# The two norms before the feed-forward part run beside the attention of later batches, and the tail is put in another order

### Which function is being tuned?

```python
# x (4, 1024, 128); 16 heads of 64; HIDDEN 384
attn = softmax(q @ k.T * 64 ** -0.5)              # per batch and head
y = (attn @ v) @ w_proj + b_proj + x
y = layernorm(y, eps=1e-6) * ln_gamma + ln_beta    # first norm
x1 = layernorm(x + y, eps=1e-5)                    # second norm
h = silu(x1 @ w_gate.T) * (x1 @ w_up.T)            # weights scaled by 1/127
out = layernorm(x1 + h @ w_down.T, eps=1e-5)       # third norm
```

### Which lines change?

The first and second norm of batches 0, 1 and 2 are made while pairs of the next batch run. Counted from the pair in which a batch's last projection is added, pair 0 has the first statistics (VectorE), pair 1 the small vectors (GpSimd) and the first application (ScalarE), pair 2 the product with gamma, pair 3 the addition of x, pair 4 the second statistics (all VectorE), and pair 5 the second small vectors (GpSimd) and the second application (ScalarE). VectorE's and ScalarE's parts stand at step 8 of a pair. All is done in place in `y_tok`; the small vectors of both halves of a batch are made in one go. Only batch 3 (groups 6 and 7) has these norms in the tail. The last pair has none of them and turns group 0 itself; the sums of the last pair are split inside it, and the tail's order on all four engines is new.

```diff
         late = ps[:, 4 * 512:6 * 512]
+        beside = ps[:, 6 * 512:8 * 512]
...
             return couple_ps[(m + 1 + (m >= MAXB)) % 2]
+        PREPARE_FROM = PB + 1
+        PREPARED = B - 1
+        def prepare_step(p):
+            at = p.number - PREPARE_FROM
+            if 0 <= at < PREPARED * PB:
+                return at // PB, at % PB
+            return None, None
...
             def pair(p, behind, last):
-                g0, g1 = Pair(pool, 0, 0), Pair(pool, 0, 1)
                 heads = slice(0, 1) if last else slice(0, 2)
-                if last:
-                    rstd_of(g0, 0, True)
+                batch, step = prepare_step(p)
                 for c in range(2):
                     tot = prob_sum[p.parity][:, c, heads, :]
                     for kt in range(1, KT):
@@ -469,57 +469,51 @@
                             pool.wait_ge(summed, p.times(2 * ADDS, done - 1))
                             a = tot
                         pool.tensor_tensor(tot, a, probs[:, kt, heads, :], ALU.add).then_inc(summed, 1)
-                        if last and done == 1:
-                            rstd_of(g1, 0, True)
-                        if last and done == 7:
-                            add_x(g0)
-                        if last and done == 8:
-                            add_x(g1)
-                        if last and done == 10:
-                            rstd_of(g0, 1, False)
-                if last:
-                    rstd_of(g1, 1, False)
...
-                pool.wait_ge(eps_added[k], g.times(1, 1))
-                pool.tensor_tensor(rstd[k][s][:, :], rstd[k][s][:, :], minus_half[:, :], ALU.pow)\
+                        if done == 2 and step in (1, 5):
+                            rstd_of(2 * batch, 2, step // 5)
+            def rstd_of(g, count, k):
+                both = slice(g % 2, g % 2 + count)
+                mean, var = mean_var[k][:, both, :, 0], mean_var[k][:, both, :, 1]
+                n = g + count if k == 2 else g // 2 + 1
+                pool.wait_ge(norm_stats[k], g + count)
+                pool.tensor_tensor(rstd[k][:, both, :], var, eps_tile[k][:, both, :], ALU.add).then_inc(eps_added[k], 1)
+                pool.tensor_tensor(shift[k][:, both, :], zeros[:, both, :], mean, ALU.subtract)\
+                    .then_inc(mean_negated[k], 1)
+                pool.wait_ge(eps_added[k], n)
+                pool.tensor_tensor(rstd[k][:, both, :], rstd[k][:, both, :], minus_half[:, both, :], ALU.pow)\
                     .then_inc(rstd_done[k], 1)
-                if shifted:
-                    pool.wait_ge(mean_negated[k], g.times(1, 1))
-                    pool.wait_ge(rstd_done[k], g.times(1, 1))
-                    pool.tensor_tensor(shift[k][s][:, :], shift[k][s][:, :], rstd[k][s][:, :], ALU.mult)\
-                        .then_inc(shift_done[k], 1)
+                pool.wait_ge(mean_negated[k], n)
+                pool.wait_ge(rstd_done[k], n)
...
+            def groups():
+                for g in range(GROUPS + 1):
+                    if g == 2:
+                        rstd_of(GROUPS - 2, 2, 0)
+                    if g == 3:
+                        add_x(GROUPS - 2)
+                        add_x(GROUPS - 1)
+                    if g == 4:
+                        rstd_of(GROUPS - 2, 2, 1)
+                    if g >= 1:
+                        rstd_of(g - 1, 1, 2)
...
                     if step == 8 and last:
-                        first_norm(Pair(act, 0, 0))
-                        first_norm(Pair(act, 0, 1))
+                        turn_kept(0)
+                    if step == 8 and prepared == 1:
+                        apply(2 * batch, 0)
+                        apply(2 * batch + 1, 0)
+                    if step == 8 and prepared == 5:
+                        apply(2 * batch, 1)
+                        apply(2 * batch + 1, 1)
                     if step == 8:
                         keep_o(p, 0, behind < 2)
...
-                    turn_kept(Pair(act, 0, 0))
+                    split_sum(p, 0, True)
+                    split_sum(p, 1, True)
                 keep_o(p, 1, False)
...
+            def apply(g, k):
+                cols = slice(g * GROUP, (g + 1) * GROUP)
+                dst = split_tiles(out_buf[g % 2] if k == 2 else y_tok[:, cols])
+                src = split_tiles(r2_buf[g % 2] if k == 2 else y_tok[:, cols])
+                if k == 2:
+                    act.wait_ge(shift_done[2], g + 1)
+                    act.wait_ge(out_free[g % 2], 16 + 16 * (g // 2))
+                else:
+                    act.wait_ge(shift_done[k], g // 2 + 1)
                 for t in range(GT):
-                    last = act.activation(dst[:, t, :], src[:, t, :], ACT.Identity, bias=shift[k][s][:, t:t + 1],
-                                          scale=rstd[k][s][:, t:t + 1])
-                last.then_inc(done, 1)
...
-            def group(g, has):
-                if has(0):
+            def groups():
+                for g in range(GROUPS):
                     silu(g, 0)
-                if g.number == 1:
-                    split_sum(end, 0, True)
-                    split_sum(end, 1, True)
-                if g.number == 2:
-                    keep_sum(end, late, False)
-                if has(2):
-                    first_norm(g.step(2))
-                if has(0):
+                    if g == 0:
+                        keep_sum(Pair(act, 0, LAST), last_spread, False)
+                    if g + 1 < GROUPS:
+                        turn_kept(g + 1)
+                    if g >= 2:
+                        apply(g - 2, 2)
+                    if g == 3:
+                        apply(GROUPS - 2, 0)
+                        apply(GROUPS - 1, 0)
+                    if g == 4:
+                        apply(GROUPS - 2, 1)
+                    if g == 5:
+                        apply(GROUPS - 1, 1)
                     silu(g, 1)
-                if has(1):
-                    turn_kept(g.step(1))
-                if has(0):
                     silu(g, 2)
-                if has(-1):
-                    third_norm(g.step(-1))
+                apply(GROUPS - 2, 2)
+                apply(GROUPS - 1, 2)
             over_pairs(act, pair, lambda p: pair(p, 2, True))
-            end = Pair(act, LAST // 2, LAST % 2)
-            over_groups(act, group)
...
                     if step == SPREAD_AT and behind:
                         ring_free(p, "SPREAD", absent)
...
             def turn(g):
-                pe.wait_ge(x1_ready, g.times(1, 1))
-                if not g.begin:
-                    pe.wait_ge(x1_t_kept, g.times(1))
+                pe.wait_ge(x1_ready, g + 1)
+                if g:
+                    pe.wait_ge(x1_t_kept, g)
+                else:
+                    pe.wait_ge(m_rows, PAIRS)
                 for t in range(GT):
-                    mm = pe.transpose(turn_ps[:, t * 128:(t + 1) * 128], x1_buf[g.number % 3][:, t * D:(t + 1) * D],
-                                      ident[:, :])
+                    tile = (g * GT + t) * D
+                    mm = pe.transpose(turn_ps[:, t * 128:(t + 1) * 128], y_tok[:, tile:tile + D], ident[:, :])
                 mm.then_inc(x1_turned, 1)
...
-            def group(g, has):
-                if has(0):
+            def groups():
+                gate_up(0, 0)
+                spread_sum(end, last_spread)
+                project_o(end.step(-1), beside)
+                gate_up(0, 1)
+                pe.wait_ge(y_added, LAST)
+                turn(1)
+                pe.wait_ge(o_kept, 2 * PAIRS)
+                pe.wait_ge(sum_kept, PAIRS)
+                gate_up(0, 2)
+                for g in range(1, GROUPS):
                     gate_up(g, 0)
-                if g.number == 2:
-                    pe.wait_ge(h_ready, g.times(HB))
-                    spread_sum(end, late)
-                if g.number == 4:
-                    pe.wait_ge(h_ready, g.times(HB))
-                    project_o(end, late)
-                if has(-1):
-                    down(g.step(-1))
-                if has(0):
+                    if g + 1 < GROUPS:
+                        turn(g + 1)
+                    down(g - 1)
+                    if g == 2:
+                        project_o(end, late)
                     gate_up(g, 1)
-                if has(1):
-                    turn(g.step(1))
-                if g.number == 0:
-                    pe.wait_ge(o_kept, 2 * PAIRS)
-                    pe.wait_ge(y_added, LAST)
-                if g.number == 2:
-                    pe.wait_ge(sum_kept, PAIRS)
-                if g.number == 4:
-                    pe.wait_ge(y_added, PAIRS)
-                if has(0):
+                    if g == 2:
+                        pe.wait_ge(y_added, PAIRS)
                     gate_up(g, 2)
+                down(GROUPS - 1)
...
                         split_sum(q, 1)
+                    if m == 8 and prepared == 0:
```

(186 more changed lines are left out.)

89 lines of the change are left out of this document (29 added, 60 removed).

### What did one profiled run look like?

The page is one execution under the profiler, slowest core; times in us unless marked ns, Lnnn a source line. Parts: engine busy times, 40 slices in busy tenths (PEclk is TensorE's granted clock), DMA queues, the critical chain, the costliest instruction groups (busy, mean ns, idle before and its releaser), DMA issues.

```text
span 1370.1 us, 23825 instructions
## 1 busy us (share of the span) xinstructions
PE 1307.0 (95%) x9481; PEld 563.5 (41%) x9481; DVE 1032.9 (75%) x1048; ACT 801.0 (58%) x911; POOL 1200.4 (88%) x566
## 2 busy tenths in 40 slices
PE   4799999999999999999999999999999999998786
PEld 2234434444444443444444444334444444432454
DVE  5867777777787777777778777777777877776674
ACT  3355566655565556665566655666656665556354
POOL 6299999999999999999999999999999999999563
PEclk9799999999999999999999999999999999999899
DMA  4000000000000000010000000010000000000011
GB/s 151 7 9 25 25 25 23 19 25 24 24 25 25 25 25 25 21 36 10 24 25 25 25 25 25 25 40 17 9 25 24 25 25 25 19 19 16 3 40 39
DMA packets 45037, 35.80 MB, mean 26 GB/s; under 512 B 22400, under 2 KB 39936, under 8 KB 44928
## 3 DMA queue, kind: packets, MB, share of 16 engines
q1 hardware_dynamic: 43120, 31.94, 8.4%
q10 hardware_dynamic: 1808, 2.36, 0.5%
HBM read 23.33 MB, written 2.36 MB: 19 GB/s over the span
## 4 chain that ended last, share of the span: by engine, by line
PE 85%; POOL 6%; DVE 4%; ACT 1%; DMA 1%; issue 1%; SPq 0%; POOLq 0%; ACTq 0%; DVEq 0%
PE ps L821 31%; PE ps L799 22%; PE ps L779 8%; PE ps L804 7%; PE ps L733 6%; PE ps L840 4%; POOL prob_sum L471 4%; PE ps L740 3%; PE ps L926 2%; DVE tile_max L1003 1%; PE ps L832 1%; POOL rstd L493 1%; PE ps L935 1%; DMA sum_t<-row_sum 1%; DMA x_tok<-in_L_attn_x_dram 1%
## 5 line engine op out<-in xcount | busy, mean ns | idle before, releaser
L471 POOL TENSOR_TENSOR prob_sum<-prob_sum,probs 128x1024 f32<-128x1024 f32 (+1 forms) x384 | 970.3, 2527 | 55.0 <-POOL prob_sum L471 0.5
L1003 DVE TENSOR_REDUCE tile_max<-ps 128x2 f32<-128x1024 f32 x512 | 586.2, 1214 | 185.2 <-PE ps L779 184.0
L584 ACT ACTIVATE probs<-ps 128x1024 f32<-128x1024 f32 x512 | 523.3, 1024 | 60.8 <-PE ps L804 31.6
L821 PE MATMUL ps<-probs,v_slot 128*64 128x512 f32 x2048 | 455.0, 595 | 0.0
L821 PEld LDWEIGHTS ps<-probs,v_slot 128*64 128x64 f32 x2048 | 153.5, 137 | 263.4 <-issue 243.2
L779 PE MATMUL ps<-k_hi,q_hi 64*128 64x512 f16 x1024 | 197.4, 383 | 13.8 <-DVE tile_max L1003 13.4
L591 ACT ACTIVATE o_raw<-ps 128x512 f32<-128x512 f32 x64 | 38.3, 598 | 280.0 <-PE ps L821 280.0
L799 PE MATMUL ps<-q_hi,k_hi 64*128 64x512 f16 x1024 | 194.5, 376 | 1.5 <-ACT probs L584 1.5
L799 PE MATMUL ps<-q_lo,k_hi 64*128 64x512 f16 x1024 | 194.2, 376 | 0.0
L799 PE MATMUL ps<-q_hi,k_lo 64*128 64x512 f16 x1024 | 194.2, 376 | 0.0
L804 PE MATMUL ps<-m_tile,ones 64*128 64x512 f16 x1024 | 194.2, 376 | 0.0
(11 more groups left out here) (93 smaller groups left out, 911.2 us busy)
## 6 DMA issues: line engine op xcount, KB each, us to landing
row_inv<-inv_dram SPq DMA_DIRECT2D x64, 256.0 KB, 3.8
w_slot<-w_split SPq DMA_DIRECT2D x31, 192.0 KB, 2.2
x_tok<-in_L_attn_x_dram SPq DMA_DIRECT2D x4, 512.0 KB, 14.0
x_slot<-x_split SPq DMA_DIRECT2D x4, 512.0 KB, 3.0
wp_slot<-in_L_attn_w_proj_dram SPq DMA_DIRECT2D x32, 64.0 KB, 2.1
sum_t<-row_sum SPq DMA_DIRECT2D x128, 2.0 KB, 1.8
out_dram<-x_split SPq DMA_DIRECT2D x8, 256.0 KB, 2.3
m_tile<-max_rows SPq DMA_DIRECT2D x64, 2.0 KB
```

The costliest lines, as they stand in the source:

```text
L471: pool.tensor_tensor(tot, a, probs[:, kt, heads, :], ALU.add).then_inc(summed, 1)
L584: act.activation(probs[:, step % KT, :, :], ring_of(f"S{step}").rearrange("p (h n) -> p h n", h=2), ACT.Exp).then_inc(exped, 1)
L821: mm = pe.matmul(o_ps[ROWS[h], :], v_slot[p.parity][:, kt, ROWS[h]], probs[:, kt, h, :], start=kt == 0, stop=kt == KT - 1)
L1003: dve.tensor_reduce(tile_max[:, m // 2::KT, m % 2], couple_of(m).rearrange("p (h n) -> p h n", h=2), AX_X, ALU.max).then_inc(row_max, 1)
```

### How long did it take before?

| what | value |
|---|---|
| three runs | 1369.85, 1371.31, 1375.78 us (median 1371.31) |
| the profiled execution's own time | 1372.05 us |
| its span | 1370.1 us |
| mean granted TensorE clock | 0.984 of full speed |
| busy, whole span | TensorE 95%, GpSimd 88%, VectorE 75%, ScalarE 58% |
| chain that ended last, by engine | TensorE 85%, GpSimd 6%, VectorE 4%, ScalarE 1%, DMA 1%, issue 1% |

### What was expected?

TensorE bounds ordinary pairs, where the change only costs; in the tail it waits for norms from three other engines. Gains of 5, 7.5 and 4 us, taken as 17: 1371.3 less 17 plus 1 is 1355 us, range 1347 to 1364.

### Faster or slower?

New time over old: 0.9847, so faster.

The change makes the kernel faster: 1352.62 us (median of 4 runs) against 1372.74 us, ratio 0.9847, 95% interval 0.9818 to 0.9877. Measured once more in the course of the experiments, it gave 1352.22 against 1372.16 us, ratio 0.9861, interval 0.9844 to 0.9879. The gain is 20 us.

What follows compares the result with a forecast made beforehand.

Steps and rivals of the forecast that it cites:

- The pairs can only cost, and cost about 1 us: Ordinary 38 us pairs, where TensorE has no gap: added norm work loses 1 us over all, up to 6 us in the range.
- GpSimd is the tight engine, but runs ahead by enough: Pairs: GpSimd has 0.72 us idle, two of eight ask some 2.5 us more; adds 3 to 4 us ahead absorb most.
- The rival: Pairs: GpSimd becomes the limit, 24 pairs take 1 us longer each, about 1378 us; no chance of its own given.
- 5 us from the last pair: Last pair: TensorE idles 5.3 of 30 us in waits passing through GpSimd's norm work; 5 us taken back.
- 7.5 us from the first 20 us of the tail: Tail's start: 5.9 us idle plus slow clock, mostly for group 1's second norm; 7.5 of 10 us taken back.
- 4 us from the rest of the tail: From 1290 to 1350 us: TensorE idles 7.6 us; with norms left only for groups 6 and 7, 4 us goes.
- The slow clock: First 20 us of the tail: granted clock 0.70, so 14.2 us of TensorE work would be about 10 at full speed.
- The drain stays at 8.5 us: After the last product: the drain of about 8.5 us is unchanged.
- the two terms of the tail: The 5 us and 7.5 us of last pair and tail's start, taken together, and the 4 us from 1290 to 1350.

### Why was the prediction right, and where its terms were off?

The forecast was 1355 us, with 1347 to 1364; the kernel took 1352.6 us, 20 us less than before. The main cause of the gain: TensorE no longer waits at the start of the feed-forward tail for the norms of the first token groups. With the norms of the first three batches made beside the attention pairs and the tail's order left as it was, the kernel gained 12.5 us (the stretch from the last weighing to the first down product fell from 25.1 to 10.3 us); with only the rest of the last pair moved forward in the tail and the norms left there, it gained 5.9 us; with both, 20 us. Part of the gain is clock and not waiting: with the three gaps at the tail's start merely filled with useless products, the old kernel gained 3.4 us (1.1 to 4.4 by the interval).

- **The pairs can only cost, and cost about 1 us.** The size is right, in part by luck: the 1 us was put down for GpSimd's added work, and what was measured has another cause. The pairs kept their period of 37.9 us, and thirty-one of them took 1169.7 us instead of 1169.4. The last pair grew by 0.8 us, for the transposes of group 0 that now stand in it and that were not counted. The applications took 3.2 us of ScalarE's gap of 4.9 us and the product with gamma 3.4 us of VectorE's time in one of 5.7 us.
- **GpSimd is the tight engine, but runs ahead by enough.** Right, and tested: the small vectors took 2.3 us where 2.5 were reckoned, without loss; with 1.9 us more of GpSimd work in each of the six pairs that have them the kernel lost about 4 us, and ScalarE's exponentials waited 26 us in all for GpSimd's adds, against 0.2 us in the changed kernel. The rival, that GpSimd becomes the limit and the change ends near 1378 us, fell with it. GpSimd's limit was nearer than the result alone would show.
- **5 us from the last pair and 7.5 us from the first 20 us of the tail.** The sum of 12.5 us is right, the first name is wrong. From the end of the last weighing to the first down product the time fell from 25.1 to 12.0 us, 13.1 us. But none of it came from inside the last pair, whose scores and weighing took as long as before: of the 5.3 us of idle time that were read in the stretch from 1240 to 1270 us, 4.4 lay behind 1264.5, after the last weighing, 3.7 of them in the wait for group 0's second norm. GpSimd's norm work stood in the chain of waits of that pair because the norm waited for it, and not because TensorE's weighing did. The first 20 us of the tail were put down mostly to group 1's second norm; it ended 3.8 of the 5.9 us of idle time there, and the other 2.1 us ended with the scaled output of the last pair but one, which VectorE made behind group 0's norm.
- **4 us from the rest of the tail, because norms are left for groups 6 and 7 only.** Too small, and the reason given does not hold by itself. The stretch from the first down product to the end of the last one fell from 72.0 to 64.3 us, 7.7 us. With the early norms alone it did not fall, it took 74.9 us: TensorE then waited 3.4 us for group 6 (0.9 before), and behind that gap and the one for the last pair's sums its products ran at half the clock. The last pair's sums, reciprocals and projection used to be spread over groups 1 to 4 and made waits of their own; with only them moved forward the stretch took 68.7 us. The prediction did not count that move at all, and it took both to reach 64.3. The mis-sized term is this one, 4 us against 7.7.
- **The slow clock.** The prediction counted 4 us of slow running at the tail's start among 10 us and took most of it back. Filling the gaps of the old kernel brought the granted clock from 0.73 to 1.00 there and the time down by 3.4 us, which is the price of the clock alone. The first stretch at the slow clock stood behind the gap for group 0's norm, not group 1's.
- **The drain stays at 8.5 us.** Right: 8.4 us.

The forecast came out 2.4 us too high: the two terms of the tail were too small by 0.6 and 3.7 us; 0.5 us of that were offset because the terms' sum of 16.5 us was taken as 17, and 1.4 us by the starting point (1371.3 us from three runs; 1372.7 us with the run beside the changed kernel).

Are norms in the tail dear as such? In the old order their cost lay at its start: with the norms of three batches taken out, the first stretch fell by 14.8 us and the rest of the tail did not fall. In the new order one batch more in the tail is not cheap. With batch 2's norms put back, the kernel took 1356.4 us, 4 us more, about a third of the 12.5 us for three batches, and the tail of the profiled execution was 7.1 us longer (83.3 us against 76.2). So a cost in proportion is not ruled out, and batches 0 and 1 were not tried by themselves. Of those 7.1 us, 3.6 are longer waits and 3.4 are slow clock, as each wait is paid twice: behind a gap of 4.0 us the granted clock fell to 0.50, and the next down product took 4.6 us instead of 2.9.

### What carries over to other kernels?

Where a steady stage leaves an engine a gap of known length at a fixed step, look in the tail for work whose inputs are long complete, and put it there in pieces that end before the gap does; add up what the tightest engine gets over a whole round of the stage, and not only at that step. In a tail, place the longest chain of the last item first, ahead of work that is ready anyway. And when a gap of TensorE is priced, look at the clock behind it too; and find out on a timeline where exactly an idle time of a coarse stretch lies before it is given to a cause.

### What did the runs show of the hardware?

- The granted clock is at one of two levels, 1.00 (2.4 GHz) and 0.50 (1.2 GHz); a figure between them, such as 0.73 over 25.1 us, is the mean of a stretch that has both. What precedes a fall is an idle stretch of TensorE. Behind the gap of 3.72 us in the old tail it was 0.50, and with the gaps filled it stayed at 1.00. This agrees with the Trainium skill, page "TensorE: Matmul & The Clock Gate", section "What's actually happening": the lower clock is the default and activity releases it. The length of the last gap alone does not decide: it fell behind one of 2.04 us in the kernel with batch 2's norms in the tail, and stayed at 1.00 behind one of 2.46 us in the changed kernel.
- The scaling of a pair's output on VectorE, which has both inputs in SBUF, costs nearly three times as much beside GpSimd's adds. At 128x1024 float32 it takes 3.36 us in the pairs of the old kernel, and 1.23 us in the changed kernel's tail, where GpSimd has nothing to do. The product with gamma, placed in the pairs, paid the same (3.37 us) and still fitted. By the Trainium skill, page "SBUF — State Buffer", section "SBUF: two separate sides", an operation of GpSimd that reads SBUF and one of VectorE with two inputs there contend for one shared pair of ports, which the first to start holds for its whole instruction; the trace agrees on VectorE's side.
- GpSimd's power on 128x4 takes 1.0 us in the tail and on 128x8 1.65 us. With the three small operations around it one group takes 1.65 us and both groups of a batch in one call 2.3 us, so that joining them saves 1 us a time.

The scaling of a pair's output, first in a pair of the kernel before, then in the changed kernel's tail:

```profile
732.91 3.36 DVE L1034 TENSOR_TENSOR o_norm<-o_raw,row_inv 128x1024 f32<-128x1024 f32 x1
...
1277.43 1.23 DVE L1033 TENSOR_TENSOR o_norm<-o_raw,row_inv 128x1024 f32<-128x1024 f32 x1 [1.97 <-DMA row_inv<-inv_dram]
```
